# Attention and feed-forward kernel on one core: first loads in contraction halves, weight flag two units ahead of the end of the opening, last tile's final layer in another block order, TensorE fillers behind it

**Profiler page.** The page is one execution under the profiler, slowest core; times in us unless marked ns, Lnnn a source line. Parts: engine busy times, 40 slices in busy tenths (PEclk is TensorE's granted clock), DMA queues, the critical chain, the costliest instruction groups (busy, mean ns, idle before and its releaser), DMA issues.

```text
span 1529.0 us, 21246 instructions
## 1 busy us (share of the span) xinstructions
PE 1518.3 (99%) x8290; PEld 1236.4 (81%) x8290; DVE 834.7 (55%) x1320; ACT 698.9 (46%) x1030; POOL 123.9 (8%) x134
## 2 busy tenths in 40 slices
PE   9999999999999999999999999999999999999998
PEld 6788888888888887888888888887888888888887
DVE  5664745547464564745547464574745547464422
ACT  5653534436353453534436354453534536354442
POOL 1001010010100101010010100201010010100000
PEclk9999999999999999999999999999999999999999
DMA  9852121222202222031222202222031221302100
GB/s 380 330 210 78 38 90 44 76 76 71 80 14 86 72 67 77 33 87 52 76 76 67 84 14 80 78 67 77 31 86 55 76 76 60 91 14 69 42 1 15
DMA packets 61618, 122.06 MB, mean 80 GB/s; under 512 B 10386, under 2 KB 33434, under 8 KB 58778
## 3 DMA queue, kind: packets, MB, share of 16 engines
q1 hardware_dynamic: 61594, 121.74, 24.9%
HBM read 69.79 MB, written 40.39 MB: 72 GB/s over the span
## 4 chain that ended last, share of the span: by engine, by line
PE 99%; DVE 0%; issue 0%; ACT 0%; POOL 0%; ACTq 0%; POOLq 0%; DVEq 0%
PE ffn_banks L493 85%; PE att_banks L675 4%; PE att_banks L617 4%; PE att_banks L634 2%; PE att_banks L665 2%; PE ffn_banks L699 1%; PE ffn_banks L708 1%; PE ffn_banks L519 0%; PE att_banks L650 0%; PE att_banks L605 0%; DVE inexact L883 0%; PE att_banks L599 0%; PE att_banks L591 0%; DVE a_lo L909 0%; ACT a_f L774 0%
## 5 line engine op out<-in xcount | busy, mean ns | idle before, releaser
L493 PE MATMUL ffn_banks<-b_hi,h_sb 128*128 128x512 f32 x1024 | 403.2, 394 | 0.0
L493 PE MATMUL ffn_banks<-b_lo,h_sb 128*128 128x512 f32 x1024 | 398.8, 389 | 0.0
L493 PE MATMUL ffn_banks<-a_hi,h_sb 128*128 128x512 f32 x1024 | 398.6, 389 | 0.0
L493 PE MATMUL ffn_banks<-a_lo,h_sb 128*128 128x512 f32 x1024 | 398.4, 389 | 0.0
L909 DVE TENSOR_TENSOR a_lo<-a_f,a_hi 128x512 fp32r<-128x512 f32 x128 | 109.6, 856 | 273.7 <-ACT a_hi L775 272.3
L774 ACT ACTIVATE a_f<-ffn_banks,vec 128x512 f32<-128x512 f32 x128 | 88.2, 689 | 367.2 <-PE ffn_banks L493 367.2
L493 PEld LDWEIGHTS ffn_banks<-b_hi,h_sb 128*128 128x128 f32 x1024 | 192.3, 188 | 45.5 <-issue 6.2
L493 PEld LDWEIGHTS ffn_banks<-a_hi,h_sb 128*128 128x128 f32 x1024 | 192.3, 188 | 39.9
L493 PEld LDWEIGHTS ffn_banks<-a_lo,h_sb 128*128 128x128 f32 x1024 | 192.3, 188 | 39.8
L493 PEld LDWEIGHTS ffn_banks<-b_lo,h_sb 128*128 128x128 f32 x1024 | 192.4, 188 | 39.3
L493 PE MATMUL ffn_banks<-ln_hi,w_sb 128*128 128x512 f32 x512 | 203.7, 398 | 2.0 <-issue 2.0
(11 more groups left out here) (105 smaller groups left out, 1572.7 us busy)
## 6 DMA issues: line engine op xcount, KB each, us to landing
blocks_dram<-blocks SPq DMA_DIRECT2D x30, 512.0 KB, 3.0
attn_t<-blocks_dram SPq DMA_DIRECT2D x60, 256.0 KB
h_bits<-in_h SPq DMA_DIRECT2D x8, 1024.0 KB, 21.7
h_sb<-h_bits SPq DMA_DIRECT2D x8, 1024.0 KB, 10.4
out<-out_sb SPq DMA_DIRECT2D x32, 256.0 KB, 2.0
x_in<-in_x SPq DMA_DIRECT2D x15, 512.0 KB, 3.6
row_blocks_dram<-row_blocks SPq DMA_DIRECT2D x15, 512.0 KB, 3.9
row_blocks<-row_blocks_dram SPq DMA_DIRECT2D x60, 128.0 KB, 3.0
```

What stands on the lines that cost most here:

```text
L493: mm = nc.tensor.matmul(psum, left, right, start=(k == 0 and part == 0), stop=(k == rows - 1 and part == 1))
```

**Old kernel.**

| | before |
|---|---|
| median of 3 runs, us | 1529.75 |
| profiled execution, us | 1530.78 |
| its span, us | 1529.0 |
| TensorE matmul busy | 1518.3 us, 99% of the span |
| VectorE busy | 834.7 us, 55% |
| ScalarE busy | 698.9 us, 46% |
| chain that ended last | PE 99% |
| granted TensorE clock, mean | 0.999 |

**Computes.**

```python
# x (32, 256, 256), ctx (32, 77, 256), float32
x = x + xattn(layernorm(x), ctx)     # 8 heads of 32, causal mask, softmax, output projection
x = x + ffn(layernorm(x))
def ffn(x):                          # 256 -> 1024 -> 1024 -> 1024 -> 256
    h = silu(tlin(x, w1, s1)) * tlin(x, w2, s2)
    h = gelu(tlin(h, h1, h1s))
    h = gelu(tlin(h, h2, h2s))
    return tlin(h, w3, s3)           # tlin(x, w, s) = einsum('bsi,oi->bso', x, w) * s; every w is -1, 0 or 1
```

**Patch.** Four edits:

- The key weights and the first group of context tokens are loaded as two halves of the contraction, each with a semaphore of its own; the two key products of that group run half by half, in two banks at once. The identity matmuls at the start are 8 instead of 14.
- In the opening, CHECK 9 stands ahead of the second layer norm's apply, T2 behind FLAG, and VX 7 and VX 8 behind FLAG, VX 8 behind READ. Network layer L1 waits for the last value drains one step later than it did.
- In the last tile's exact path the final layer runs blocks 0 and 2 up to the seventh of eight contraction chunks, then their last chunk, then block 1; then, as a second step, block 3. Each block has a bank of its own. The first step's scaling, addition and store are of three blocks (384 rows), the second's of one.
- Behind the whole program TensorE runs 18 identity matmuls into a bank that nobody reads.

```diff
-    ("Q", 0, 1), ("CHECK", 10, 0), ("ADD", 0, 0), ("LN2S", 0, 0), ("K", 0, 1), ("V", 0, 1),
-    ("LN2A", 0, 0), ("BIAS", 0, 1), ("VADD", 0, 1), ("CHECK", 9, 0), ("T2", 0, 0), ("COUNT", 0, 0),
-    ("VX", 6, 0), ("VD", 6, 0), ("VX", 7, 0), ("VD", 7, 0), ("FLAG", 0, 0), ("VX", 8, 0), ("READ", 0, 0), ("VD", 8, 0),
+    ("Q", 0, 1), ("CHECK", 10, 0), ("ADD", 0, 0), ("LN2S", 0, 0), ("K", 0, 1), ("V", 0, 1), ("CHECK", 9, 0),
+    ("LN2A", 0, 0), ("BIAS", 0, 1), ("VADD", 0, 1), ("COUNT", 0, 0), ("VX", 6, 0), ("VD", 6, 0), ("FLAG", 0, 0), ("T2", 0, 0),
+    ("VX", 7, 0), ("VD", 7, 0), ("READ", 0, 0), ("VX", 8, 0), ("VD", 8, 0),
...
+ENDING = (((0, 0, 7), (2, 0, 7), (0, 7, 8), (2, 7, 8), (1, 0, 8)), ((3, 0, 8),))
...
-            sp.dma_start(w_att_sb[:, 1], w_att[:, 1]).then_inc(k_w_loaded, 16)
-            load_later_ctx(0)
+            for k in range(KD):
+                sp.dma_start(w_att_sb[:, 1, k], w_att[:, 1, k]).then_inc(k_w_loaded[k], 16)
+                part = slice(GROUP * k, GROUP * (k + 1))
+                sp.dma_start(c_later[:, part], ctx_later[:, part]).then_inc(first_loaded[k], 16)
...
-                            pe.wait_ge(vx_done, (NCH + 1) // 2 - 1)
+                            pe.wait_ge(vx_done, (NCH + 1) // 2 - 2)
...
+                            if n == 0 and i == 1:
+                                pe.wait_ge(vx_done, (NCH + 1) // 2 - 1)
...
+                        if a is None and not general:
+                            for j, k0, k1 in ENDING[n]:
+                                at = l4_place(f, j)
+                                for k in range(k0, k1):
+                                    if j == 0:
+                                        pe.wait_ge(h3_done, KH * f + k + 1)
+                                    for part, rows in enumerate((a_hi, a_lo)):
+                                        mm = nc.tensor.matmul(at, rows[:, k, j * P:(j + 1) * P], w3_sb[:, k, :],
+                                                              start=(k == 0 and part == 0), stop=(k == KH - 1 and part == 1))
+                            mm.then_inc(l4_ready, 1)
...
+                    if step == "KX" and n == 0:
+                        for k in range(KD):
+                            pe.wait_ge(k_w_loaded[k], 16)
+                            pe.wait_ge(first_loaded[k], 16)
+                            for m in range(HG):
+                                mm = nc.tensor.matmul(fb[:, m, :], wk_sb[:, k, m * P:(m + 1) * P], later_tokens(0, GROUP)[:, k, :],
+                                                      start=(k == 0), stop=(k == KD - 1))
+                                if k == KD - 1:
+                                    mm.then_inc(kx_ready, 1)
+                    if step == "KX" and n > 1:
...
-            spin(14)
-            pe.wait_ge(k_w_loaded, 16)
+            spin(8, fb[:, 3])
...
                 whole_program(pe, lambda f, a, b: one_pass(f, a, b, False))
+                spin(18, ab[:, 3])
...
+                        rows = out_rows(a, n)      # last tile: blocks 0 to 2, then block 3
+                        count = rows.stop - rows.start
+                        src = fb[:, rows, 0:D] if a is None else fb[:, 2 + n, :].rearrange("p (j d) -> p j d", j=2)
+                        nc.vector.tensor_tensor(out_sb[:, rows, :], src, s3_sb.unsqueeze(1).broadcast_to([P, count, D]), ALU.mult)\
```

More of the change, by code:

```diff
@@ L228, in build_kernel @@
         x_loaded, x2_loaded, ctx_loaded, stored = sem("x_loaded"), sem("x2_loaded"), sem("ctx_loaded"), sem("stored")
-        k_w_loaded, v_w_loaded = sem("k_w_loaded"), sem("v_w_loaded")
+        k_w_loaded, v_w_loaded = [sem(f"k_w_loaded{k}") for k in range(KD)], sem("v_w_loaded")
         q_w_loaded, o_w_loaded = sem("q_w_loaded"), sem("o_w_loaded")
@@ L253, in build_kernel @@
         k_there, v_there, q_ready, q_done = sem("k_there"), sem("v_there"), sem("q_ready"), sem("q_done")
+        first_loaded = [sem(f"first_loaded{k}") for k in range(KD)]
         later_loaded = [sem(f"later_loaded{g}") for g in range(NG)]
@@ L317, in build_kernel, with out_rows @@
                 at += len(general_chunks(s, n))
+        def out_rows(a, n):
+            if a is None:
+                return (slice(0, 3), slice(3, 4))[n]
+            return slice(2 * n, 2 * n + 2)
         block = es.enter_context(nc.Block())
@@ L449, in one_pass @@
                     if step == "L4":
-                        half = slice(2 * n, 2 * n + 2)
-                        sp.wait_ge(out_ready, 2 * f + n + 3)
                         dst = out_tiles[f] if isinstance(f, int) else out_tiles[bass.ds(f, 1)].rearrange("a p j d -> (a p) j d")
-                        sp.dma_start(dst[:, half, :], out_sb[:, half, :]).then_inc(stored, 16)
-            sp.dma_start(w_att_sb[:, 1], w_att[:, 1]).then_inc(k_w_loaded, 16)
-            load_later_ctx(0)
+                        for half in (n,) if a is not None else (0, 1)[:2 * n]:
+                            rows = out_rows(a, half)
+                            sp.wait_ge(out_ready, 2 * f + half + 3)
+                            sp.dma_start(dst[:, rows, :], out_sb[:, rows, :]).then_inc(stored, 16)
+            for k in range(KD):
+                sp.dma_start(w_att_sb[:, 1, k], w_att[:, 1, k]).then_inc(k_w_loaded[k], 16)
+                part = slice(GROUP * k, GROUP * (k + 1))
+                sp.dma_start(c_later[:, part], ctx_later[:, part]).then_inc(first_loaded[k], 16)
             sp.dma_start(x_in[:], x_tiles[0]).then_inc(x_loaded, 16)
@@ L514, in signal, with l4_place, spin @@
                     nc.tensor.drain().then_inc(sem_, 1)
-            def spin(count):
+            def l4_place(f, j):
+                if isinstance(f, int) and f == NT - 1:
+                    return fb[:, j, 0:D]
+                return fb[:, 2 + j // 2, j % 2 * D:(j % 2 + 1) * D]
+            def spin(count, bank):
                 for _ in range(count):
-                    nc.tensor.matmul(fb[:, 3, 0:P], id32[:], id32[:], start=True, stop=True)
+                    nc.tensor.matmul(bank[:, 0:P], id32[:], id32[:], start=True, stop=True)
             def one_pass(f, a, b, general):
@@ L568, in one_pass @@
                             pe.wait_ge(gelu3_done, KH * f + KH - 1)
[L569 to L579, removed]
@@ L580, in one_pass @@
-                        if general:
-                            signal(l4_ready, general)
-                        else:
-                            mm.then_inc(l4_ready, 1)
+                        if a is None and not general:
[8 more added lines that the diff above has]
+                            mm.then_inc(l4_ready, 1)
+                        else:
+                            for i in range(2):
+                                j = 2 * n + i
+                                hi, lo = (lambda k: a_hi[:, k, j * P:(j + 1) * P]), (lambda k: a_lo[:, k, j * P:(j + 1) * P])
+                                wait_h = h3_done if j == 0 else None
+                                at = l4_place(f, j)
+                                if general:
+                                    for h in range(KD):
+                                        product_general(at[:, h * P:(h + 1) * P], c0 + (KD * i + h) * KH,
+                                                        f, KH, hi, lo, wait_h if h == 0 else None, KH * f, w_is_moving=True)
+                                else:
+                                    mm = product(at, lambda k: w3_sb[:, k, :], KH, hi, lo, wait_h, KH * f, w_is_moving=True)
+                                if general and ((a is None and n == 1) or (a is not None and i == 1)):
+                                    signal(l4_ready, general)
+                            if not general:
+                                mm.then_inc(l4_ready, 1)
@@ L703, in one_pass @@
                         pe.wait_ge(v_w_loaded, 16)
-                        pe.wait_ge(later_loaded[2 * P * n // GROUP], 16)
+                        if 2 * P * n >= GROUP:
+                            pe.wait_ge(later_loaded[2 * P * n // GROUP], 16)
                         for i, c in enumerate(c for c in (2 * n, 2 * n + 1) if c < NCH):
@@ L710, in one_pass @@
                         mm.then_inc(vx_ready, 1)
-                    if step == "SPIN":
-                        spin(n)
                     if step == "FLAG":
@@ L913, in one_pass @@
                             dve.wait_ge(stored, 32 * f + 32)
-                        nc.vector.tensor_tensor(out_sb[:, 2 * n:2 * n + 2, :],
-                                                fb[:, 2 + n, :].rearrange("p (j d) -> p j d", j=2),
-                                                s3_sb.unsqueeze(1).broadcast_to([P, 2, D]), ALU.mult).then_inc(out_scaled, 1)
+                        rows = out_rows(a, n)
+                        count = rows.stop - rows.start
+                        src = fb[:, rows, 0:D] if a is None else fb[:, 2 + n, :].rearrange("p (j d) -> p j d", j=2)
```

(5 more changed lines are left out.)

**Outcome.** The kernel needs nearly the same time, 0.25% less.

| | before | after |
|---|---|---|
| median of 10 runs, us | 1529.68 (1529.08 to 1530.80) | 1525.90 (1525.45 to 1526.16) |
| profiled execution, us | 1530.78 | 1526.0 |
| its span, us | 1529.0 | 1524.2 |

The ratio is 0.9975, 95% interval 0.9965 to 0.9985: 3.8 us less. The forecast was 1525.8 us.

A forecast was written before the change was run, and what follows sets the result against it. TensorE is busy 99% of the span, so only gaps at the two ends and the tail behind it can give time. Start 1.6, flag 1.1 and end 1.3 sum to 4.0 us: 1529.75 becomes about 1525.8 us, range 1524.2 to 1527.9.

The forecast's parts named there:

- The flag: Opening, before L1: flag and read run under VX 7 and VX 8, the branch itself stays; gain 1.1 us.
- T2, the input of L1, as a second limit: Opening, before L1: T2's low half now ends about where L1 wants to start; no separate size given.
- The start: Kernel start: eight identity matmuls and half loads let key products end near 9.7 instead of 11.36 us; gain about 1.6 us.
- the strongest way to the other side: Warm-up gap keeps key products at half rate, costing 3.4 us; slow identity matmuls outlast the store; 1531 us; slower: chance 0.05.
- The end: Last tile: filled wait and smoother restart, smaller last VectorE operations and smaller last store together gain 1.3 us.
- the block order: Last tile's final layer: the 0.42 us wait for the last a_lo is filled and the restart is smoother; gain 0.6 us.
- the smaller last scaling and addition: Last tile: two VectorE operations over 256 instead of 512 columns, about 0.42 instead of 0.69 us each; gain 0.5 us.
- the smaller store: End of the last tile: the last store is half as large; estimated gain 0.2 us.
- The fillers: Behind the program: 36 instructions at 0.107 us end near 1526 us, ahead of the store's landing, and cost nothing.

**Why the forecast time was right, and some of its terms were not.**

The time was forecast at 1525.8 us and measured at 1525.9 us, but only because the errors of its terms cancelled, which was luck. The main cause of the gain is the place of the flag, the value that every engine branches on before the main program: with the order around it put back alone the kernel took 1529.78 us, 3.9 us more than the changed kernel and as much as the kernel before.

- **The flag, 1.1 us forecast, 3.9 us measured.** The forecast took the branch itself to stay as a cost and counted mainly a shorter wait in front of it; that step failed. The profile before already showed TensorE idle for 2.03 us ahead of L1, the first layer behind the branch. Where the flag is late, 2.1 to 2.25 us pass from the flag's being written to L1's first matmul, in three profiles; how they divide between reading the flag, jumping and fetching code is not shown. With the flag summed two steps of the opening earlier, it is there at 59.7 us. TensorE reads it while the value products VX 7 run and VX 8 is queued behind them, and goes on to L1 without a gap: 2.3 us less before L1. With only the check of the weights put early and the flag left late, the kernel took 1529.33 us, so the 2.19 us check that the forecast named was not what held TensorE. The Trainium skill, Advanced Engine Details and Errata, section Sequencer and Instruction Queues, says that other engine instructions can be read and queued while the sequencer executes a control instruction. The trace agrees: the queued value products ran on, with no idle piece before L1 at 62.68 us.
- **The clock behind the gap was missing from the sum.** With the old order the 2 us of idle time were followed by a granted clock of 0.50, the 1.2 GHz level, and by matmuls at half rate: 1.7 us in the profile of the kernel with the order put back and again in the one where only the check stood early. By the mean granted clock of each run it came in 13 of the 20 runs of these two kernels: those at 1.000 have a median of 1528.3 us, 2.4 us above the changed kernel, and those below 1.000 one of 1529.9 us. The kernel before shows the gap in its profile but no fall of the clock there. In its 46 later runs (1528.1 to 1533.0 us) seven read 0.997 and took 1531.3 us or more, so the clock was low for longer in some; where in the program, no profile shows.
- **T2, the input of L1, as a second limit** (its low half would end about where L1 wants to start) was right in its time and cost TensorE's matmuls nothing: the low half ended at 62.39 us, the first weight load of L1 waited 0.19 us for it, and by the timeline L1's matmuls began at 62.45 us without idle time.
- **The start, 1.6 us forecast, 1.42 us in the traces, 0.95 us in the medians** (1526.85 us with the start put back). The forecast had the key products run in part at half rate and the value products behind them begin at 9.7 us. That mechanism held: in four more profiles with this start the value products began at 9.38 to 10.01 us with no gap ahead. What the sum missed is that the old start varies too. With it put back the value products began at 10.88 us and not at 11.36 us as in the one profile the forecast went by. In the changed kernel's own profile something else was the limit. The key products ran at full rate from 5.09 us. Two more transfers are issued ahead, so the value weights are issued at 3.56 us instead of 2.61 us, and they landed at 9.62 us, 0.9 us after TensorE had run dry. The Trainium skill, TensorE: Matmul & The Clock Gate, Part 1, describes a gate with two clock levels whose moment of change differs between runs with where the first matmul falls. The traces agree that it differs: with one and the same start the key products took 3.60, 4.17, 4.70, 4.74 and 4.79 us in five profiles. With whole loads and the short warm-up the kernel took 1527.92 us, 2.0 us more, though three of its ten runs were as fast as the changed kernel: in the profile TensorE stood idle for 0.79 us, and the key products took 5.87 us behind the gap. The forecast had named half rate behind such a gap as the strongest way to the other side; no run with the loads in halves shows it.
- **The end, 1.3 us forecast, 0.96 us in the medians.** TensorE's last useful product ended 4.59 us earlier than before (1522.94 against 1518.35 us), of which 3.93 us came from further up: the block order gave 0.66 us (0.6 forecast). The last addition ended 5.11 us earlier: the smaller last scaling and addition gave 0.52 us (0.5 forecast). For the 0.2 us of the smaller store no run shows anything: the last store took 3.6 us with 128 KB and 2.8 us with 256 KB, both without fillers. The old end costs 0.96 us when the fillers, the 18 identity matmuls behind the program, are left out of both kernels.
- **The fillers, "cost nothing" forecast, 1.1 us measured** (1524.77 us without them, the shortest time of all). The step that failed compared their end with the store's landing alone, and put that landing behind their end. They ended at 1522.4 us, the store landed at 1521.1 us, and the span ended 1.8 us behind the fillers: they were the last to finish.

Undone one by one, the parts are worth 3.9, 0.95, 0.96 and -1.1 us, 4.7 us together, against 3.8 us measured for all. The remainder of 0.9 us lies within the intervals of the ratios (about 1.5 us each way) and is not explained further.

**What to carry to other kernels.**

Bring the value that a branch hangs on so far ahead of the branch that TensorE has work queued while it reads the value and jumps (here 2.6 us of matmuls covered a wait of 2.1 to 2.25 us); price a gap on a busy TensorE by the idle time and by the half-rate stretch that may follow it. Shorten a warm-up only when the data behind it are there without a gap, and look at which load is pushed back by splitting an earlier one. Work added behind the last useful instruction can set the end itself: here the span ended 1.8 us behind the last filler, but only 0.4 us behind the last store's landing in the kernel without fillers. Before a term is priced from one profile, ask whether another execution of the same code would show the same.

**What the runs showed of the hardware.**

- The identity matmuls at the start of the changed kernel took 0.226 us per instruction and at the end 0.116 us, while the granted clock read 1.00 in both stretches. In the first 8 us the rate shows in the durations alone; at 65 us the granted clock showed the fall.
- Gaps of 1.97 and 2.33 us at 62 to 65 us were each followed by a fall of the granted clock to 0.50; one of 2.03 us in the kernel before was not. A gap of 0.98 us at 8.7 us in the changed kernel hardly slowed the value products (3.72 us against 3.45 us), while behind one of 0.79 us at 5.4 us, with whole loads, the key products took 5.87 us instead of 3.43 us.
- From the flag's being written in SBUF to the first matmul behind the branch passed 2.08, 2.13 and 2.25 us where TensorE had nothing queued.
- A store of 128 KB took 1.8 us to land while TensorE was running fillers and 3.6 us with TensorE idle, though the bulk of its packets had moved as early in both; in the second case a few packets came up to 2 us later. That the running matmuls are the reason is not shown. The two stores of the kernel before, 256 KB each, took 4.2 us both, the first though TensorE was busy for most of it. Why is open.
